# Two-layer transformer on eight cores: row maxima of the softmax in two halves, and identity matmuls ahead of and between the first group's maxima

## The chip, the cores and the metric

The kernel runs on all 8 NeuronCores of one Trainium2 chip, every core with the same program on its own share of the data. The metric is the device time of the slowest core in microseconds (us). There is no exchange between the cores, so a core's time is that of its own chain of work.

## The reference

Two pre-norm layers act on x of shape (2, 1024, 512), in float32. What matters here is the attention of layer 0; the rest is named for its place.

```python
x = x + attn0(layernorm(x))      # 32 query heads, 8 key/value heads, head size 16, rotary, causal softmax
x = x + layernorm(x) @ kernel + bias
x = x + linear_attn(layernorm(x))   # 32 heads of 128 with decay, a gate and an output projection
x = x + routed_lora_ffn(layernorm(x))

# attn0
scores = einsum('bqhd,bkhd->bhqk', xq, xk) / sqrt(HEAD_DIM)
scores = where(causal, scores, -inf)
probs = softmax(scores)
out = einsum('bhqk,bkhd->bqhd', probs, xv) @ Wo
```

Each core computes the rows of one quarter of one batch element, and for that the attention of the rows before them too: all 1024 positions of layer 0, all 32 heads.

## The kernel before, in words

**Stages.** A first block, `project_qkv`, normalizes x, transposes it, projects q, k and v on TensorE, applies the rotation and stores q and k in DRAM, each cut into three bf16 parts. A second block, `softmax_attend`, is the attention and the place of nearly the whole change. Between the two blocks all engines wait for each other. A third block holds the output projection, the first feed-forward and all of layer 1.

**Groups.** The attention goes through 8 groups (one key/value head and its 4 query heads, REP = 4). Query and key parts of a group lie stacked in `QT` and `KT`, 96 rows (STACK), in one of 3 slots (KEPT), loaded by SyncE (`load_group`, `load_heads`). Group 0 is loaded in two column halves, the second one, and then the last stores, in `finish_parts`.

**Row maxima.** For each group TensorE first computes all scores with queries in rows, in 22 pieces (`SLOTS`, here M0 to M21): M0 and M1 hold 4 heads of query tiles 0 and 1, M2 to M5 two heads of tiles 2 and 3, M6 to M21 one head of tiles 4 to 7. Each piece is a few matmuls (line 803) and a masking matmul per head (line 806) into one of two pairs of banks, `ps_s`. VectorE reduces it to maxima (line 763). Piece n may be written when piece n - 2 has been read (line 856, semaphore `s_read`). The 32 maxima per row of a group are cut into three bf16 parts by four small operations of VectorE (`max_parts`), transposed by TensorE (`turn_max`, line 869) through the same ring of two bank pairs, copied by VectorE to `mx_T` (line 774), and sent by a DMA of SyncE to rows 96 to 98 of `QT` (line 676). With them there, the second pass of scores subtracts the maximum inside the matmul.

**Second pass.** 9 units per group (`UNITS`), each 4 scores, one per head (`score`, line 827, 512 columns, two banks in turn), exponentiated by ScalarE (line 726), masked on the diagonal by GpSimd (line 704), then multiplied by V on TensorE (`values`, line 845). Units 0 and 1 have only queries of tiles 0 to 3, the first half. The first score of a group waits for the maxima's DMA (line 816). `keep` and `back` copy and transpose a finished group's result; `back` also uses the ring `ps_s`.

**Order.** All engines of the block follow one list, `ORDER`, sorted by due times that are written by hand: unit U is due at U, piece k of group g at 9 g + MAX_AT[k]. So group g + 1's maxima run between group g's scores. In steady state the list has, from the transposition on: T, M4, score, M5, two scores, V, score, M6, score, M7, V, M8, score, M9, two scores, M10, score, M11, V, where T is the previous group's `turn_max`. The 22 pieces of group 0 come first and alone; then M0 to M3 of group 1, T of group 0, M4, M5 and the first score. In the list before, the first 12 scores and one V lie ahead of M15 of group 1.

**Other work of the block.** Wo and the feed-forward kernel (1 MB each) are loaded to the room of the later result `O`, split by ScalarE (line 717, 8 copies) and GpSimd (line 695, 8 subtractions), all ahead of the first exponential and the first causal mask in those engines' programs. SyncE issues: second half of group 0, last stores, groups 1 and 2, both weights, and then per group the maxima's DMA, a later group's load and layer 1's first weights.

Of the kernel before, what the change touches and what calls it, by code (L numbers as in the profile page):

```python
# [24 lines left out]
P = 128  # L25
# [10 lines left out]
FILLER_WEIGHT = 1e-30  # L36

# [108 lines left out]
def project_qkv(nc, signals, banks, x_dram, w_dram, tables_dram, sign_dram, constants, row_weights_dram, X, V, KT,  # L146
# [7 lines left out]
    with ExitStack() as ctx:  # L154
# [77 lines left out]
        with nc.Block() as block:  # L232
# [259 lines left out]
            def _(pe):  # L492
# [20 lines left out]
                for n in range(BLOCKS):  # L513
                    for k in range(NT):
# [21 lines left out]
                        if k == 2:  # L536
                            turn_v(n)


def load_heads(sp, g, QT, KT, Q_dram, K_dram, q_in, k_in, cols=slice(0, SEQ)):  # L540
# [5 lines left out]
    for part, count in ((0, 3), (1, 2), (2, 1)):  # L546
# [4 lines left out]
        query = Q_dram[REP * g:REP * (g + 1), 0:HEAD_DIM * count, cols]  # L551
        sp.dma_start(QT[rows, slot, :, cols], query.rearrange("h r n -> r h n")).then_inc(q_in, 16)
# [3 lines left out]
def softmax_attend(nc, signals, pairs, finish_parts, late_stored, prefetch, load_first_turn, buf, E, V, O, QT, KT,  # L556
# [8 lines left out]
    with ExitStack() as ctx:  # L565
# [21 lines left out]
        TURN_AFTER = 4  # L587
        RING = E.shape[1]
        SCALE = HEAD_DIM ** -0.5
        MT = MAX_PARTS * REP * TILES  # L590
        STEPS = 4

        stream = []
# [15 lines left out]
        placed = [(NU * e[1] + (MAX_AT[e[2]] if e[0] == "max" else TURN_AT), 0, e) for e in stream]  # L609
        placed += [(U + AHEAD.get((U % NU, j), j / REP), 1, ("score", U, j)) for U in range(ALL) for j in range(REP)]  # L610
        placed += [(U + VALUES_AT[U % NU], 2, ("values", U)) for U in range(ALL)]
# [8 lines left out]
        mx_part = core.sb("att_max_part", [P, 2, MAX_PARTS, REP, TILES], BF16)  # L620
        mx_T = core.sb("att_max_T", [MT, 2, P], BF16)
# [34 lines left out]

        def max_rows(slot):
            return slot[0:MT, 0, 0:P // 2].bitcast(BF16)

# [5 lines left out]
        with nc.Block() as block:  # L665
            @block.sync
            def _(sp):
                finish_parts(sp)
                for g in range(1, KEPT):
                    load_group(sp, g)  # L670
                for n, (weight, _, _) in enumerate(prefetch):
                    sp.dma_start(w_raw[n][:, :, :], weight.rearrange("(c p) n -> p c n", p=P)
                                 ).then_inc(w_in[n], 16)
                for g in range(GROUPS):
                    sp.wait_ge(s_read, IN_S[("turn_max", g)] + 1)
                    sp.dma_start(QT[STACK:ROWS, g % KEPT, :, :].rearrange("m h (q n) -> m h q n", n=P),
# [14 lines left out]
            def _(pool):  # L691
# [6 lines left out]
                for U in range(ALL):  # L698
# [8 lines left out]
                    if U == ALL - 2 * NU:  # L707
                        sum_weights(pool, nc.gpsimd, buf, 0)
# [1670 lines left out]
```

## Time and profile before

| | |
|---|---|
| median of 3 runs | 1011.78 us (1011.09 to 1012.34) |
| the profiled execution | 1009.8 us |
| its span on the slowest core (core 0) | 1008.3 us, so 1.5 us lie around the span |
| spans of the 8 cores | 1006.0 to 1008.3 us |
| granted TensorE clock, mean | 0.971 to 0.976 |
| TensorE busy in the span | 953.6 us (95%) |

The profile gives each engine's instructions with start and duration in us from the span's start. Duration of a matmul is modelled and includes its pipeline; what one costs in a stream is the distance from its start to the next start. TensorE has two clock levels, 1.2 GHz (shown as 0.50) and 2.4 GHz (1.00). In this profile the first block reaches to about 72 us, the attention to about 344 us.

### The profile page before, as it was taken

Reading aid. Unit: us, or ns where it says so; the run is one execution under the profiler, and the core shown is the slowest. Engines: PE = TensorE matmul, PEld = TensorE weight load, DVE = VectorE, ACT = ScalarE, POOL = GpSimd, SP = SyncE. Lnnn points to the kernel's source line nnn. Section 1 sums busy time; section 2 is a strip of 40 time slices with the busy share of each in tenths; the row PEclk is TensorE's granted clock in tenths of the full one; section 3 lists DMA queues with packets and bytes.
Section 4 is the critical chain, followed back from the end, with each engine's and each line's share of the span. In section 5 each row is a group of like instructions: output and inputs, shape, how many; then the busy total and the mean of one; then the engine's idle time right before and its main releaser. Section 6 shows DMA issues by size and latency. Waiting matters only on the chain.

```text
span 1008.3 us, 17755 instructions; the slowest of 8 cores (1006.0 to 1008.3 us)
## 1 busy us (share of the span) xinstructions
PE 953.6 (95%) x6954; PEld 765.1 (76%) x6954; DVE 566.6 (56%) x954; ACT 533.8 (53%) x930; POOL 481.7 (48%) x435
## 2 busy tenths in 40 slices
PE   3969899999999899889999999999999999999998
PEld 2853344444443477889999999999999999999996
DVE  4569677777773167754445445544544544544524
ACT  4430777676678544835554554554455455455432
POOL 5430511111134442747657665765766666576440
PEclk9985799999999999999999999999999999999999
DMA  6138023113300000231342232133133213403200
GB/s 203 48 108 194 10 42 59 30 37 82 83 27 2 11 1 1 84 93 34 105 125 55 93 106 94 54 106 125 36 112 106 84 64 105 118 30 105 70 27 21
DMA packets 41385, 72.91 MB, mean 72 GB/s; under 512 B 5686, under 2 KB 10998, under 8 KB 41303
## 3 DMA queue, kind: packets, MB, share of 16 engines
q1 hardware_dynamic: 41303, 71.78, 24.9%
q8 instruction: 55, 0.90, 0.4%
q14 instruction: 27, 0.22, 0.1%
HBM read 67.11 MB, written 4.46 MB: 71 GB/s over the span
## 4 chain that ended last, share of the span: by engine, by line
PE 54%; DVE 5%; POOL 3%; ACT 2%; issue 1%; DVEq 0%; ACTq 0%
PE bank L1830 21%; PE bank L1807 13%; PE bank L1820 4%; PE bank L1918 4%; PE bank L1879 3%; POOL l_qg_lo L1026 2%; PE bank L1279 2%; PE bank L1908 1%; PE bank L1894 1%; PE bank L1905 1%; POOL l_prior_keys_values L1458 1%; PE bank L2122 1%; PE bank L1895 1%; PE bank L1906 1%; DVE l_partial_sums L1664 1%
## 5 line engine op out<-in xcount | busy, mean ns | idle before, releaser
L763 DVE TENSOR_REDUCE att_max<-bank 128x1 f32<-128x640 f32 (+7 forms) x176 | 176.2, 1027 | 48.2 <-PE bank L806 45.5
L726 ACT ACTIVATE att_exp<-bank 128x512 f32<-128x512 f32 x288 | 161.4, 598 | 60.8 <-PE bank L827 56.7
L704 POOL TENSOR_SCALAR_AFFINE_SELECT att_exp<-att_exp 128x512 f32<-128x512 f32 x64 | 41.0, 659 | 171.9 <-ACT att_exp L726 171.7
L1683 DVE TENSOR_TENSOR l_prior_keys_values<-l_prior_keys_values,l_k_scales 128x256 f32<-128x256 f32 x96 | 100.7, 1087 | 38.2 <-ACT l_prior_keys_values L1547 38.1
L803 PE MATMUL bank<-att_KT,att_QT 96*128 96x512 bf16 (+3 forms) x384 | 108.5, 364 | 11.0 <-PEq L232 7.5
L1026 POOL TENSOR_TENSOR l_qg_lo<-l_qg_raw,l_qg_hi 128x512 fp32r<-128x512 f32 x64 | 84.8, 1336 | 54.6 <-ACT l_qg_hi L1016 54.6
L827 PE MATMUL bank<-att_QT,att_KT 99*128 99x512 bf16 (+3 forms) x384 | 102.4, 334 | 8.7 <-DMA att_QT<-att_max_T 4.4
L1830 PE MATMUL bank<-l_kv_first_hi,l_rows 128*128 128x256 f32 x672 | 108.8, 284 | 0.0
L1830 PE MATMUL bank<-l_kv_second_hi,l_rows 128*128 128x256 f32 x672 | 108.0, 282 | 0.0
L1830 PEld LDWEIGHTS bank<-l_kv_first_hi,l_rows 128*128 128x128 f32 x672 | 92.0, 188 | 1.6
L1830 PEld LDWEIGHTS bank<-l_kv_second_hi,l_rows 128*128 128x128 f32 x672 | 91.4, 188 | 1.7 <-ACT l_kept_products L1531 1.1
L827 PEld LDWEIGHTS bank<-att_QT,att_KT 99*128 99x128 bf16 x384 | 31.3, 98 | 69.6 <-ACT att_exp L726 43.3
L1807 PE MATMUL bank<-l_own,l_qg_hi 128*128 128x256 f32 x512 | 76.5, 286 | 3.5 <-POOL l_qg_lo L1026 2.7
L1026 POOL TENSOR_TENSOR l_kv_first_lo<-l_kv_first_raw,l_kv_first_hi 128x512 fp32r<-128x512 f32 x36 | 45.5, 1295 | 69.2 <-DVE l_kv_first_sum_raw L1042 55.5
L845 PE MATMUL bank<-att_exp,V_columns 128*32 128x512 f32 (+3 forms) x768 | 76.6, 495 | 1.1 <-POOL att_exp L704 1.1
L803 PEld LDWEIGHTS bank<-att_KT,att_QT 96*128 96x128 bf16 x384 | 36.1, 104 | 49.2 <-DVE att_max L763 22.8
L1807 PEld LDWEIGHTS bank<-l_own,l_qg_hi 128*128 128x128 f32 x512 | 66.9, 191 | 6.2 <-POOL l_qg_lo L1026 6.2
L1538 ACT ACTIVATE l_prior_keys_values<-bank 128x256 f32<-128x256 f32 x48 | 18.4, 383 | 100.3 <-DVE l_prior_keys_values L1667 100.3
L1026 POOL TENSOR_TENSOR l_kv_second_lo<-l_kv_second_raw,l_kv_second_hi 128x512 fp32r<-128x512 f32 x32 | 40.2, 1287 | 51.2 <-DVE l_kv_second_sum_raw L1042 51.2
L1523 ACT ACT_TABLE_LOAD x32 | 41.1, 1283 | 44.5 <-PE bank L1807 44.4
L1531 ACT COPY l_kept_products<-bank 128x512 f32<-128x512 f32 x48 | 28.2, 587 | 56.7 <-PE bank L1830 56.7
L806 PE MATMUL bank<-mask_query_key,identity_bf 128*128 128x128 bf16 x256 | 58.1, 240 | 0.0
(281 smaller groups left out, 2079.8 us busy)
## 6 DMA issues: line engine op xcount, KB each, us to landing
l_qg_raw<-in_L_weights SPq DMA_DIRECT2D x64, 256.0 KB, 3.7
l_kv_first_raw<-in_L_weights SPq DMA_DIRECT2D x32, 256.0 KB, 4.3
l_decays<-in_decays SPq DMA_DIRECT2D x16, 512.0 KB, 5.7
l_out_raw<-in_L_weights SPq DMA_DIRECT2D x32, 256.0 KB, 2.9
l_kv_second_raw<-in_L_weights SPq DMA_DIRECT2D x32, 256.0 KB, 4.4
query_parts<-att_exp SPq DMA_DIRECT2D x24, 128.0 KB, 2.4
att_QT<-query_parts SPq DMA_DIRECT2D x7, 384.0 KB, 6.0
att_exp<-in_L_attn_qkv SPq DMA_DIRECT2D x7, 256.0 KB, 8.7
```

Source lines behind the costliest of these rows:

```text
L704: nc.gpsimd.affine_select(e, e, [[0, REP], [1, P]], ALU.is_ge, zero, base=0, channel_multiplier=-1).then_inc(causal, 1)
L726: nc.scalar.activation(E[:, U % RING, j, :], score_bank(i), ACT.Exp, scale=SCALE).then_inc(e_ready, 1)
L763: dve.tensor_reduce(mx[:, g % 2, heads[0]:heads[-1] + 1, q], columns(slot, q, len(heads), step), AX_X, ALU.max).then_inc(s_read, 1)
L803: mm = pe.matmul(flat[:, to + a:to + b], QT[0:STACK, g % KEPT, j, q * P:(q + 1) * P], KT[0:STACK, g % KEPT, a:b], start=True, stop=not dia ...
L806: mm = pe.matmul(flat[:, to + b - P:to + b], ident_b[:, :], mask_s[:, :], start=False, stop=True)
L827: mm = pe.matmul(score_bank(i)[:, a:b], KT[:, g % KEPT, key * P:(key + 1) * P], QT[:, g % KEPT, j, q * P:(q + count) * P], start=True, sto ...
L845: mm = pe.matmul(ps_oT[half][WIDE * j:WIDE * (j + 1), c:c + b - a], V[:, first:first + WIDE], E[:, U % RING, j, a:b], start=(key == 0), st ...
L1026: nc.gpsimd.tensor_tensor(lo, raw, hi, ALU.subtract).then_inc(buf.split_lo, 1)
L1523: nc.scalar.activation(to, ps_ring[BANK[g, what]].rearrange(shape[0], **shape[1]), func).then_inc(taken, 1)
L1683: ins = dve.tensor_tensor(keys, keys, buf.k_scales[:, HP * g:HP * g + HP, t:t + 1].broadcast_to([P, HP, P]), ALU.mult)
L1807: mm = pe.matmul(bank[:, WIDTH * h:WIDTH * (h + 1)], own_weight(g, what, weight, c, at + P * h, P), x[:, c, :], start=(k == 0), stop=(k == ...
L1830: mm = pe.matmul(to, x[:, i, rows, P * c:P * (c + 1)], weight[:, HALF * c:HALF * (c + 1)], start=(start and k == 0), stop=(stop and k == 3 ...
```

## The change

- The maxima of a group are turned and sent in two halves. Half 0 (query tiles 0 to 3, M0 to M5) is cut by VectorE behind M5 to M8, and its `turn_max` stands behind M10 of the same group; half 1 has the place of the old one (for group 0: behind M0 of group 1, with its four cutting steps done at once). Unit 0 waits for half 0 alone, unit 2 (`LOW_UNITS`) for half 1.
- Group 0: the eight scores of units 0 and 1 follow M13 to M20 of group 0, V of units 0 and 1 stand around M21. Scores of units 2 to 5 are due slightly earlier. The pieces of groups 1 to 3 are due later against the scores (`late`), less and less; from M12 of group 3 the list is the old one with the extra turn behind each M10.
- Identity matmuls (`keep_busy`): 30 (`PROJECTED_FILLERS`) after the last projection of the first block; 2 behind each of M0 to M12 of group 0, 1 behind M13 to M21, 2 behind M0 to M5 of group 1.
- SyncE: groups 1 and 2 and the weights are issued later: half 0's maxima first, then group 1, half 1's maxima, Wo, group 2, the feed-forward kernel. Queries of a group are loaded in two DMAs per part, not one, so a group takes 9 issues, not 6. `QT` is laid out by half.
- The 8 weight copies of ScalarE and 8 subtractions of GpSimd are spread over units 4 (`SPLIT_FROM`) to 11, one each behind a unit's last exponential and behind its mask.

```diff
@@ project_qkv, tensor
                         if k == 2:
                             turn_v(n)
+                pe.wait_ge(lo_done, TILES)
+                keep_busy(pe, ps_x[0], ident_f, PROJECTED_FILLERS)
@@ load_heads
-        query = Q_dram[REP * g:REP * (g + 1), 0:HEAD_DIM * count, cols]
-        sp.dma_start(QT[rows, slot, :, cols], query.rearrange("h r n -> r h n")).then_inc(q_in, 16)
+        for half in range(cols.start // BLOCK, cols.stop // BLOCK):
+            query = Q_dram[REP * g:REP * (g + 1), 0:HEAD_DIM * count, BLOCK * half:BLOCK * (half + 1)]
+            sp.dma_start(QT[rows, slot, half, :, :], query.rearrange("h r n -> r h n")).then_inc(q_in, 16)
@@ softmax_attend, the list
+        LOW_TURNED = LOW + STEPS
         for n in range(GROUPS + 1):
-            for i in range(NS if n < GROUPS else 0):
-                if n and i == TURN_AFTER:
-                    stream.append(("turn_max", n - 1))
-                stream.append(("max", n, i))
-        stream.append(("turn_max", GROUPS - 1))
+            for k in range(NS if n < GROUPS else 0):
+                if n and k == (1 if n == 1 else STEPS):
+                    stream.append(("turn_max", n - 1, 1))
+                stream.append(("max", n, k))
+                if k == LOW_TURNED:
+                    stream.append(("turn_max", n, 0))
+        stream.append(("turn_max", GROUPS - 1, 1))
+        FIRST_SCORES, FIRST_VALUES = 13, (20, 21)
+        def late(g, k):
+            return max(0, 2 - 0.8 * (g - 1 + max(k, 1) / NS)) if g else 0
@@ sync
-                for g in range(1, KEPT):
-                    load_group(sp, g)
-                for n, (weight, _, _) in enumerate(prefetch):
...
                 for g in range(GROUPS):
+                    load_maxima(g, 0)
+                    if g == 0:
+                        load_group(sp, 1)
+                    sp.wait_ge(max_in[g % KEPT], 32 * (g // KEPT) + 16)
+                    load_maxima(g, 1)
+                    if g == 0:
+                        for n, (weight, _, _) in enumerate(prefetch):
+                            if n:
+                                load_group(sp, 2)
+                            sp.dma_start(w_raw[n][:, :, :], weight.rearrange("(c p) n -> p c n", p=P)
+                                         ).then_inc(w_in[n], 16)
@@ gpsimd, in the loop over units, behind the mask
+                    if 0 <= U - SPLIT_FROM < KC * len(prefetch):
+                        n, c = divmod(U - SPLIT_FROM, KC)
+                        pool.wait_ge(w_split, KC * n + c + 1)
+                        nc.gpsimd.tensor_tensor(w_lo[:, c, :], w_raw[n][:, c, :], w_hi[:, c, :], ALU.subtract
+                                                ).then_inc(w_rest, 1)
@@ scalar, behind an exponential
+                        if j == REP - 1 and 0 <= U - SPLIT_FROM < KC * len(prefetch):
+                            n, c = divmod(U - SPLIT_FROM, KC)
+                            act.wait_ge(w_in[n], 16)
+                            nc.scalar.copy(prefetch[n][1][:, c, :], w_raw[n][:, c, :]).then_inc(w_split, 1)
@@ vector
+                        if LOW - 1 <= k < LOW - 1 + STEPS:
+                            max_parts(g, 0, k - LOW + 1)
                         if k == NS - 1:
-                            for step in range(1 if g + 1 < GROUPS else STEPS):
-                                max_parts(g, step)
+                            for step in range(1 if 0 < g < GROUPS - 1 else STEPS):
+                                max_parts(g, 1, step)
@@ tensor
-                    if u == 0 and j == 0:
-                        pe.wait_ge(max_in[g % KEPT], 16 * (g // KEPT + 1))
+                    if u in (0, LOW_UNITS) and j == 0:
+                        pe.wait_ge(max_in[g % KEPT], 32 * (g // KEPT) + (32 if u else 16))
...
                         scores_for_max(slot, g, k)
+                        if g == 0 or (g == 1 and k < LOW):
+                            keep_busy(pe, ps_oT[1], ident_f, 1 if g == 0 and k >= FIRST_SCORES else 2)
```

## Rows read from the trace of the kernel before

**Rows 1.** Windows: busy us of each engine, then TensorE's clock, DMA share, GB/s.
```profile
78.00:100.00 22.00, 19.75 (x72) 6.95 (x70) 20.24 (x23) 0.00 (x0) 0.00 (x0) 0.50 0.93 203
...
200.00:300.00 100.00, 97.31 (x777) 44.22 (x775) 78.33 (x97) 71.32 (x127) 21.57 (x31) 1.00 0.28 60
```

**Rows 2.** Windows of one us: where the granted clock falls, where it rises.
```profile
66.00:67.00 1.00, 0.00 (x0) 0.00 (x0) 1.00 (x2) 0.31 (x1) 0.00 (x0) 0.92 0.00 0
...
114.00:115.00 1.00, 1.00 (x8) 0.57 (x6) 0.84 (x2) 0.60 (x1) 0.12 (x1) 0.69 0.00 0
```

**Rows 3.** Timeline: last projection, last rotation, first maxima (start, us, engine).
```profile
63.51 1.10 PE L530 MATMUL bank<-qkv_xT_lo,qkv_w_hi 128*128 128x512 f32 x4
...
67.17 4.63 DVE L454 TENSOR_TENSOR att_exp<-rope_products,att_exp 128x512 bf16<-128x512 f32 x4
...
72.13 0.27 PE L803 MATMUL bank<-att_KT,att_QT 96*128 96x128 bf16 x1 [7.52 <-PEq L232]
...
73.18 0.69 DVE L763 TENSOR_REDUCE att_max<-bank 128x4 f32<-128x512 f32 x1 [1.37 <-PE bank L806]
```

**Rows 4.** The page's costliest groups: all 176 reductions of the maxima.
```profile
L763 DVE TENSOR_REDUCE att_max<-bank 128x1 f32<-128x640 f32 (+7 forms) x176 | 176.2, 1027 | 48.2 <-PE bank L806 45.5
```

**Rows 5.** Groups by form, VectorE, 72 to 330 us: M18 to M21, M14 to M17.
```profile
L763 DVE TENSOR_REDUCE att_max<-bank 128x1 f32<-128x1024 f32 x32 | 38.3, 1220 | 8.1 <-PE bank L806 8.0
L763 DVE TENSOR_REDUCE att_max<-bank 128x1 f32<-128x896 f32 x32 | 34.6, 1087 | 11.2 <-PE bank L806 11.0
```

**Rows 6.** Timeline from the end of group 0's maxima to the first exponential.
```profile
97.30 0.18 DVE L745 CAST att_max_part<-att_max 128x32 bf16<-128x32 f32 x1
...
102.06 0.21 DVE L774 COPY att_max_T<-bank 96x128 bf16<-96x128 bf16 x1
...
102.29 0.81 SPq L676 DMA_DIRECT2D att_QT<-att_max_T  x1
...
102.92 2.18 ACT L717 CAST wo_hi<-attention_out 128x512 fp32r<-128x512 f32 x4 [31.85 <-DMA attention_out<-in_L_attn_Wo]
...
106.03 0.61 PE L827 MATMUL bank<-att_QT,att_KT 99*128 99x512 bf16 x1 [1.52 <-DMA att_QT<-att_max_T]
...
107.74 1.28 ACT L726 ACT_TABLE_LOAD   x1
```

**Rows 7.** Timeline of SyncE: first issue of group 1, first of group 2.
```profile
80.05 0.73 SPq L549 DMA_DIRECT2D att_KT<-key_parts  x1
...
83.39 0.70 SPq L549 DMA_DIRECT2D att_KT<-key_parts  x1
```

**Rows 8.** Timeline: V of unit 0, a score, M15 of group 1.
```profile
116.71 1.07 PE L845 MATMUL bank<-att_exp,V_columns 128*32 128x512 f32 x8
...
117.71 0.39 PE L827 MATMUL bank<-att_QT,att_KT 99*128 99x512 bf16 x1
...
117.93 0.54 PE L803 MATMUL bank<-att_KT,att_QT 96*128 96x512 bf16 x2
```

**Rows 9.** Timeline of VectorE: turned maxima of groups 1 and 6.
```profile
134.23 0.22 DVE L774 COPY att_max_T<-bank 96x128 bf16<-96x128 bf16 x1 [0.55 <-PE bank L869]
...
284.51 0.22 DVE L774 COPY att_max_T<-bank 96x128 bf16<-96x128 bf16 x1 [0.55 <-PE bank L869]
```

**Rows 10.** Timeline, group 4: unit 27's first score; reductions M8 to M11; M10; M11.
```profile
197.43 0.39 PE L827 MATMUL bank<-att_QT,att_KT 99*128 99x512 bf16 x1 [0.50 <-DMA att_QT<-att_max_T]
...
200.17 3.51 DVE L763 TENSOR_REDUCE att_max<-bank 128x1 f32<-128x640 f32 x4 [0.42 <-PE bank L806]
...
201.27 0.49 PE L803 MATMUL bank<-att_KT,att_QT 96*128 96x512 bf16 x2
...
201.87 0.49 PE L803 MATMUL bank<-att_KT,att_QT 96*128 96x512 bf16 x2
```

**Rows 11.** Waits of TensorE, 115 to 310 us: total, times, longest.
```profile
PE bank L827 <- DMA att_QT<-att_max_T: 2.5, 6, 0.6
```

**Rows 12.** Timeline: 16 calls of the identity matmul late in the kernel (32 records).
```profile
987.29 3.73 PE L60 MATMUL bank<-identity_f 128*128 128x128 f32 x32
```

More of the change, by code:

```diff
@@ L608, in softmax_attend, with at @@
         KEEP_AT, BACK_AT = (7.21, 11.58), 12.22
[L609 to L611 removed]
+        FIRST_SCORES, FIRST_VALUES = 13, (20, 21)
+        def late(g, k):
+            return max(0, 2 - 0.8 * (g - 1 + max(k, 1) / NS)) if g else 0
+        def at(event):
+            if event[0] == "max":
+                _, g, k = event
+                return NU * g + MAX_AT[k] + late(g, k)
+            if event[0] == "turn_max":
+                _, g, half = event
+                if (g, half) == (0, 1):
+                    return at(("max", 1, 0)) + 0.01
+                return NU * g + TURN_AT + late(g + 1, STEPS) if half else at(("max", g, LOW_TURNED)) + 0.01
+            U = event[1]
+            if event[0] == "score":
+                if U < LOW_UNITS:
+                    return MAX_AT[FIRST_SCORES + REP * U + event[2]]
+                return U + AHEAD.get((U % NU, event[2]), event[2] / REP) - max(0, 6 - U) / 8
+            return MAX_AT[FIRST_VALUES[U]] if U < LOW_UNITS else U + VALUES_AT[U % NU]
+        placed = [(at(e), 0, e) for e in stream]
+        placed += [(at(e), 1, e) for e in (("score", U, j) for U in range(ALL) for j in range(REP))]
+        placed += [(at(e), 2, e) for e in (("values", U) for U in range(ALL))]
         for G in range(GROUPS):
@@ L655, in diagonals, with queries_in @@
             return sum(key == q for U in range(units) for key, q, _ in UNITS[U % NU])
+        def queries_in(g):
+            return 96 * (g // KEPT + 1) - (0 if g % KEPT else 48)
         def max_rows(slot):
@@ L713, in _ @@
             def _(act):
-                for n, (_, w_hi, _) in enumerate(prefetch):
-                    act.wait_ge(w_in[n], 16)
-                    for c in range(KC):
-                        nc.scalar.copy(w_hi[:, c, :], w_raw[n][:, c, :]).then_inc(w_split, 1)
                 act.wait_ge(late_stored, 16 * LATE_STORES)
@@ L736, in _, with max_parts @@
             def _(dve):
-                def max_parts(g, step):
-                    slot, base = g % 2, STEPS * g
-                    m, rest, part = mx[:, slot, :, :], mx_rest[:, slot, :, :], mx_part[:, slot, :, :, :]
+                def max_parts(g, half, step):
+                    slot, base = g % 2, STEPS * (2 * g + half)
+                    m, rest = (of[:, slot, :, HALF * half:HALF * (half + 1)] for of in (mx, mx_rest))
+                    part = mx_part[:, slot, half, :, :, :]
                     if step == 0:
-                        dve.wait_ge(s_read, IN_S[("max", g, NS - 1)] + 1)
+                        dve.wait_ge(s_read, IN_S[("max", g, NS - 1 if half else LOW - 1)] + 1)
                         if g >= 2:
-                            dve.wait_ge(s_ready, IN_S[("turn_max", g - 2)] + 1)
+                            dve.wait_ge(s_ready, IN_S[("turn_max", g - 2, half)] + 1)
                         dve.tensor_copy(part[:, 0, :, :], m).then_inc(max_step, 1)
```

60 lines of the change are left out of this document (31 added, 29 removed).

## The prediction

> **What bounds the kernel now.** I read the page first, then windows, to see where the attention leaves TensorE short. From 200 to 300 us TensorE is busy 97.3 of 100 us, VectorE 78, ScalarE 71 [rows 1]: TensorE is the bound, and one group takes (284.51 - 134.23) / 5 = 30.06 us [rows 9]. From 78 to 100 us it is another engine: VectorE is busy 20.2 of 22 us, ScalarE and GpSimd do nothing, and TensorE shows 19.8 only because it runs at 0.50, its 1.2 GHz level [rows 1]. The windows of one us say when that began and ended: the last projection matmul ends at 64.6, VectorE goes on with the rotation to 67.17 + 4.63 = 71.8, only then does the block end and M0 start at 72.13 [rows 3]; the clock falls near 67 and rises near 114.4 [rows 2]. The timeline of what follows shows a chain: group 0's maxima read by 97.3, turned and copied at 102.27, their DMA landed at 106.03, the first score then [rows 6]. ScalarE waits for Wo until 102.9, makes eight copies of some 0.55 us and loads its table at 107.74. So some 40 us of the attention pass at other limits than TensorE's, and only what shortens these or adds to the 30 us groups counts. The last two views are one steady period [rows 10] and TensorE's waits [rows 11].
>
> **The start, part by part.** Work moved into the stretch of group 0's maxima is nearly free, for VectorE sets its length.
> 1. The 30 identity matmuls: 32 records take 3.73 us [rows 12], and a call leaves two, so (3.73 - 0.28) / 31 x 2 = 0.22 us per call, 6.7 us in all. They run from 64.6 to 71.3 and end 0.8 us ahead of the block's end. Cost nothing; the rotation covers them. At half clock they would end near 78 and cost 6 us; they keep the clock they start at, so I exclude that.
> 2. With the clock at 1.00 the eight matmuls ahead of the first reduction take 0.4 us less: it starts at 72.8, not 73.18.
> 3. All reductions of a group take VectorE 176.2 / 8 = 22.0 us [rows 4], M14 to M17 4 x 1.09 and M18 to M21 4 x 1.22 of it [rows 5], M11 to M13 about 0.95 each, so M0 to M10 about 10.1. Between them: M1 waits 0.35 (two identity matmuls and its own 0.64 lie between), four cutting steps of 0.18 or less [rows 6], 0.7. M10 is read at 84.0, the turned half copied at 84.2. The DMA took 106.03 - 102.27 = 3.8 us before [rows 6]; it lands at 88.0. VectorE has M11 to M13 until 87.2, TensorE nothing until the score at 88.0, M14 is ready for reading at 88.8: VectorE loses 1.6 us (bounds 0 and 3). V of unit 0 holds M21 up by 0.2. M21 is read at 72.8 + 22.0 + 0.35 + 0.7 + 0.2 + 1.6 + 0.2 = 97.85, against 97.3 before. TensorE has in each of these slots a piece (0.43 to 0.48 at full clock), a score and an identity matmul (0.22 each), under the 1.09 to 1.22 of VectorE. So the identity matmuls cost nothing here either.
> 4. Four cutting steps of half 1 in a row: 0.9. Then M0 of group 1 (0.7), a wait of 0.85 for M1, which may not be written before M0 is read. Of the 22.0 us, M0 to M13 make 22.0 - 9.0 = 13.0; with another 0.7 of steps, a copy 0.2 and the ring's gap at M11 0.55, M13 is read and M15 starts at 97.85 + 0.9 + 0.85 + 13.0 + 0.7 + 0.2 + 0.55 = 114.05. Group 1 must have landed for M0 at about 98: its six issues took 83.39 - 80.05 = 3.3 us before [rows 7], nine take some 5, from 85.1 to 90; eight us are left for the landing, so nothing is waited for. Half 1's DMA, from 99.7, is in at 103.5; its first reader stands behind M5, near 105.
> 5. In the kernel before M15 started at 117.93 [rows 8]: 3.9 us later, with 12 scores and one V done where now 19 and two are. A score is 117.93 - 117.71 = 0.22 us, a V 117.71 - 116.71 = 1.0 [rows 8], so 7 x 0.22 + 1.0 = 2.5. **Ahead at this point: 3.9 + 2.5 = 6.4 us** (bounds 4.5 and 8).
>
> **What the groups then give back or gain.**
> 6. The first score's wait for the maxima is gone: half 0 is sent 20 us ahead. It was 2.5 us in 6 groups by the records, 0.57 in group 4 from the end of V at 196.86 to 197.43 [rows 10, 11]. 7 groups x 0.5 = 3.5 us gained.
> 7. The turn of half 0 is one more tenant of the ring, placed right behind M10. The piece behind it, M11, may now be written only when M10 is read; before, when M9 was. In group 4 M8 to M11 are reduced back to back from 200.17 to 203.68 [rows 10]: M10 is read at 203.68 - 0.95 = 202.7, and a cutting step in between makes it 202.9. M11 started at 201.87. TensorE has only one score to put between, and V and all else stand behind M11 in its program. So 1.05 us lost per group, in groups 2 to 7 (group 1's is in item 4): 6.3 us lost. That VectorE has slack elsewhere doesn't help, for its next waits are for TensorE. Bounds: 0.5 each, if the pieces run that much earlier against VectorE, and 1.3.
> 8. The eight copies of 0.55 us move between exponentials, ScalarE being 71% busy; a score waits for the exponential two before it. If ScalarE's idle time takes them, 0; if each delays TensorE in full, 4.4. In the stretch of group 4 one of two such places would hold TensorE up by 0.45 and one by nothing; 1.5 in all. GpSimd's 1.24 us subtractions sit behind masks that V wants only a unit later: nothing; its queue holds only the next unit's mask, and the last subtraction is due for `back` of group 0 at about the time it ends.
> 9. In groups 1 to 3 the pieces come closer together, 22 in 8.2 units' time, not 9, which needs 22.0 + some 3 us of VectorE's small work in about 28: now and then TensorE waits. 1.0 lost (0 to 3).
> 10. SyncE's three more issues per group (0.42 each) delay the later group's load by 1.3 us, 20 us ahead of its use; nothing.
>
> **Sum:** 6.4 + 3.5 - 6.3 - 1.5 - 1.0 = 1.1 us gained. The profiled execution took 1009.8 us (its span 1008.3 and 1.5 around it), 2.0 under the median of 1011.78; it becomes 1008.7, and on the median's scale 1010.7. What follows the attention is a chain from its end and moves along. This is within 0.2% (2.0 us), about what a measurement of this kernel tells from no change.
>
> **The clock.** In group 0's stretch TensorE will be busy some 75 to 90% of the time at full level. In the tail and the steady groups the level stays at 1.00, in group 0's it stayed at 0.50 for 47 us even at 90% busy [rows 1, 2]. The Trainium skill, TensorE: Matmul & The Clock Gate, "HAM oscillation", says that idle gaps between bursts make the gate close again; by it the wait of item 3, 2.1 us in which TensorE has nothing, is the one risky place. The row agrees that idleness closes it: matmuls ended at 64.6 and the level fell at about 67.
>
> **Rivals.**
> *A, the ring wait is mostly absorbed (28%).* TensorE reaches M10 a little earlier once the maxima's wait is gone, and some scores behind it would have waited for ScalarE anyway; then 0.7 per group, and the copies and the closer pieces cost nothing. 6.4 + 3.5 - 4.2 = 5.7 gained, 1006.1. For it: TensorE still waits on ScalarE in the steady groups, 30.06 us against some 27 of work. Against it: after V, ScalarE has run dry, so those waits follow TensorE's own order and move along.
> *B, the copies on ScalarE decide (18%).* Each delays the score and the mask behind it in full, 8 x 0.55 = 4.4, not 1.5: 1.8 lost, 1013.6. It ends slower than before from 0.33 us per copy on. For it: one place of group 4 shows it; against it: ScalarE's idle share.
> *C, the clock falls in the wait of item 3 (10%).* Then M14 to M21 run at 0.50: piece, score and identity matmul take 1.75 us per slot, not VectorE's 1.15, 8 x 0.6 = 4.8 us until it is back: 3.7 lost, 1015.5. The identity matmuls then do not do what they are for. For it: the fall 2.4 us after the last matmul; against it: the gap is shorter.
> *Forecast (44%)*, 1010.7, with a range of its own from 1008.7 to 1012.7.
>
> **How the numbers follow.** Faster by over 0.2% (below 1009.8): all of A and a quarter of the forecast's case, 0.38. Slower (above 1013.8): C, and the part of B and of the forecast's case in which the ring's 1.3 us is reached as well, 0.26. The rest, 0.36. The range 1005.5 to 1015.0 takes in A, B and most of the bounds of items 5 and 7; C's far side is left out.
>
> **What would show it.** Clock 1.00 from 20 to 130 us; first reduction near 72.8; turned half 0 copied near 84.2, its first score near 88; M21 of group 0 read near 98; M15 of group 1 near 114 (item 5). Distance between turned second halves of later groups 30.6 us, not 30.06 (items 6 and 7), with a VectorE wait of 0.7 to 1 us ahead of M11. A period of 30.1 or less would prove item 7 wrong and A right; a fall of the clock near 88 would prove C; waits of scores on ScalarE in units 4 to 12 longer by over 3 us together would prove B.

## The result, and the profile after

The changed kernel takes 1015.32 us (median of 20 runs), the kernel before 1011.32 (20 runs); the ratio is 1.0044, 95% interval 1.0032 to 1.0057. It is slower by 0.44%, 4.4 us by the ratio (the medians differ by 4.0), where 1.1 us gained was forecast; the time lies just above the range. In some executions, and in three of the four batches of experiments below in all of them, some cores ran at a lower clock: the ratios leave out the executions that this slowed clearly, and positions and spans of those three batches are read from cores 0, 1, 4 and 5, which kept their clock.

The page of the slowest core (core 1, span 1013.9 us): TensorE's busy time, the granted clock in 40 slices, and the reductions, which answer to [rows 4].

```profile
PE 964.0 (95%) x7116; PEld 780.9 (77%) x7116; DVE 572.9 (57%) x994; ACT 533.6 (53%) x930; POOL 481.9 (48%) x435
...
PEclk9999999999999999999999999999999999999999
...
L809 DVE TENSOR_REDUCE att_max<-bank 128x1 f32<-128x640 f32 (+7 forms) x176 | 176.4, 1026 | 45.5 <-PE bank L859 43.9
```

The same line of the kernel before:

```profile
PEclk9985799999999999999999999999999999999999
```

The dip of the third to fifth slice is gone; VectorE's reductions cost what they did. Averaged over the cores, the output projection starts at 348.3 us, before at 344.6; from there to the end both take the same (663.3 and 663.1). The loss is all in the attention.

Timeline of the changed kernel's core 1, from the 30 identity matmuls to M15 of group 1 (start, us, engine). It answers to [rows 3, 6, 8].

```profile
64.62 6.86 PE L61 MATMUL bank<-identity_f 128*128 128x128 f32 x60
...
72.98 0.69 DVE L809 TENSOR_REDUCE att_max<-bank 128x4 f32<-128x512 f32 x1 [0.99 <-PE bank L859]
...
83.66 0.21 DVE L822 COPY att_max_T<-bank 48x128 bf16<-48x128 bf16 x1
...
84.39 4.81 DVE L809 TENSOR_REDUCE att_max<-bank 128x1 f32<-128x768 f32 x5 [0.53 <-PE bank L859]
...
86.25 0.39 PE L880 MATMUL bank<-att_QT,att_KT 99*128 99x512 bf16 x1
...
95.60 1.22 DVE L809 TENSOR_REDUCE att_max<-bank 128x1 f32<-128x1024 f32 x1 [0.58 <-PE bank L859]
...
112.35 0.54 PE L856 MATMUL bank<-att_KT,att_QT 96*128 96x512 bf16 x2
```

The start does more than was forecast. Its lead is what item 5 counts: the time by which the changed kernel reaches a place earlier, and the scores (0.22 us) and V (1.0 us) that it has done beyond the other. The first score stands at 86.25 with no wait ahead of it, not at 88.0, and VectorE runs five reductions back to back across that place. M15 of group 1 starts at 112.35 (112.16 when both kernels are set to the same first maxima), so the lead is 117.93 - 112.16 + 2.5 = 8.3 us, not 6.4.

Windows of the changed kernel's core 1. The clock is 1.00 where it was 0.50 before [rows 1, 2], but falls once, near 172 us; this was so on four of the eight cores (0, 1, 4, 7) and cost 1.5 us there (T2 to T3, below, 32.76 and not 31.27).

```profile
90.00:114.00 24.00, 22.24 (x169) 12.79 (x167) 21.87 (x32) 9.80 (x18) 3.08 (x5) 1.00 0.56 123
...
171.00:172.00 1.00, 0.69 (x4) 0.30 (x5) 0.92 (x2) 0.42 (x1) 0.00 (x0) 1.00 0.90 150
172.00:173.00 1.00, 1.00 (x11) 0.38 (x13) 0.56 (x1) 0.17 (x1) 0.00 (x0) 0.74 1.08 213
...
175.00:176.00 1.00, 1.00 (x6) 0.61 (x5) 0.49 (x1) 0.42 (x2) 0.00 (x0) 0.56 0.21 53
```

The turned second halves on core 2, one of the four cores whose clock did not fall; they answer to [rows 9]. T1 means the copy of group 1's second half, and so on.

```profile
128.93 0.22 DVE L822 COPY att_max_T<-bank 48x128 bf16<-48x128 bf16 x1 [0.74 <-PE bank L924]
...
161.85 0.22 DVE L822 COPY att_max_T<-bank 48x128 bf16<-48x128 bf16 x1 [0.51 <-PE bank L924]
...
193.12 0.22 DVE L822 COPY att_max_T<-bank 48x128 bf16<-48x128 bf16 x1 [0.68 <-PE bank L924]
...
223.98 0.22 DVE L822 COPY att_max_T<-bank 48x128 bf16<-48x128 bf16 x1 [0.68 <-PE bank L924]
...
315.53 0.22 DVE L822 COPY att_max_T<-bank 48x128 bf16<-48x128 bf16 x1 [3.70 <-PE bank L924]
```

The steady distance is 223.98 - 193.12 = 30.86 us (30.6 forecast, 30.06 before); over T3 to T7 it is 122.41, before 119.64, so 0.69 lost per group. The kernel before is read here on core 0, its slowest; against the mean of its cores (119.24 for T3 to T7) the leads below are smaller by 0.5 us at T1 and 0.9 at T7. But T1 to T2 takes 32.92, before 29.86, and contains 33 scores and 8 V, not 36 and 9. With the work weighed as in item 5, the lead was 8.3 us at M15, 6.1 at T1, 1.3 at T2, -0.2 at T3, -2.9 at T7. The largest drop, 4.8 us, is in the one period from T1 to T2.

### The profile page after: what moved, and what is told of

It reads as the page before. It is cut to its first block, busy times and chain, and to the rows that moved or that the text cites. A ratio compares the mean times of both kernels' runs of the same rounds, so it can differ in the third digit from the quotient of the medians.

```text
span 1013.9 us, 18185 instructions; the slowest of 8 cores (1009.4 to 1013.9 us)
## 1 busy us (share of the span) xinstructions
PE 964.0 (95%) x7116; PEld 780.9 (77%) x7116; DVE 572.9 (57%) x994; ACT 533.6 (53%) x930; POOL 481.9 (48%) x435
## 4 chain that ended last, share of the span: by engine, by line
PE 54%; DVE 5%; POOL 3%; ACT 2%; issue 1%; DVEq 0%; ACTq 0%
PE bank L1885 21%; PE bank L1862 13%; PE bank L1875 4%; PE bank L1973 4%; PE bank L1934 3%; POOL l_qg_lo L1081 2%; PE bank L1334 2%; PE bank L1963 1%; PE bank L1949 1%; PE bank L1960 1%; POOL l_prior_keys_values L1513 1%; PE bank L2177 1%; PE bank L1950 1%; PE bank L1961 1%; DVE l_partial_sums L1719 1%
## 5 line engine op out<-in xcount | busy, mean ns | idle before, releaser
L856 PE MATMUL bank<-att_KT,att_QT 96*128 96x512 bf16 (+3 forms) x384 | 96.3, 328 | 6.0 <-DVE att_max L809 4.7
L856 PEld LDWEIGHTS bank<-att_KT,att_QT 96*128 96x128 bf16 x384 | 33.9, 98 | 39.8 <-DVE att_max L809 21.2
L859 PE MATMUL bank<-mask_query_key,identity_bf 128*128 128x128 bf16 x256 | 52.6, 220 | 0.0
```

The lines of the kernel that those rows point to most:

```text
L856: mm = pe.matmul(flat[:, to + a:to + b], queries(g, j, q, 1)[0:STACK, :], KT[0:STACK, g % KEPT, a:b], start=True, stop=not diagonal)
L859: mm = pe.matmul(flat[:, to + b - P:to + b], ident_b[:, :], mask_s[:, :], start=False, stop=True)
```

## The experiments

Each ratio is to the kernel before in the same batch; medians of different batches are not comparable, ratios are. Distances are between turned second halves, T0 to T7.

### First batch

**turn_moved**, the turn of half 0 behind M11 in groups 1 to 7:

```diff
-                return NU * g + TURN_AT + late(g + 1, STEPS) if half else at(("max", g, LOW_TURNED)) + 0.01
+                if half:
+                    return NU * g + TURN_AT + late(g + 1, STEPS)
+                return at(("max", g, LOW_TURNED + 1)) + 0.04 if g else at(("max", g, LOW_TURNED)) + 0.01
```

> For groups 1 to 7 the turn of the first half stands behind M11 and the V that follows it, not right behind M10 (group 0 keeps its place). If the ring wait of M11 is what lengthened the steady groups (30.6 predicted, 30.86 us seen against 30.06 before), their period falls to 29.7 to 30.0 us, below the kernel before, since the wait for the maxima's DMA stays gone; over groups 1 to 7 that is 6 to 7 us in all, and the fall of the clock near 172 us on four cores, behind the same wait in group 2, goes too, 1.5 us more: about 1007 to 1009. Rival: the wait moves to the next piece or the extra cutting steps are what costs; then the period stays over 30.5 and the time over 1013.

Measured: ratio 0.999 (0.9962 to 1.0018), spans 1005.6 to 1007.4. Around the turn of group 4, first the changed kernel (core 2), then this one (core 0); it answers to [rows 10]:

```profile
230.39 1.82 DVE L809 TENSOR_REDUCE att_max<-bank 128x1 f32<-128x640 f32 x2
...
230.67 0.49 PE L856 MATMUL bank<-att_KT,att_QT 96*128 96x512 bf16 x2
...
231.26 0.24 PE L924 MATMUL bank<-identity_bf,att_max_part 128*48 128x128 bf16 x1
231.43 0.11 PEld L880 LDWEIGHTS bank<-att_QT,att_KT 99*128 99x128 bf16 x2
231.43 0.39 PE L880 MATMUL bank<-att_QT,att_KT 99*128 99x384 bf16 x2
...
232.27 0.50 PE L856 MATMUL bank<-att_KT,att_QT 96*128 96x512 bf16 x2 [0.45 <-DVE att_max L809]
...
232.76 1.07 PE L898 MATMUL bank<-att_exp,V_columns 128*32 128x384 f32 x16
```

```profile
230.80 1.07 PE L900 MATMUL bank<-att_exp,V_columns 128*32 128x384 f32 x16
231.80 0.24 PE L926 MATMUL bank<-identity_bf,att_max_part 128*48 128x128 bf16 x1
231.97 0.39 PE L882 MATMUL bank<-att_QT,att_KT 99*128 99x384 bf16 x2
...
232.20 0.49 PE L858 MATMUL bank<-att_KT,att_QT 96*128 96x512 bf16 x2
```

In the changed kernel M11 waits 0.45 us for M10's reduction, as item 7 said, with V behind it. Moved by one piece, the turn stands behind V and nothing waits. The steady distance is 253.05 - 223.03 = 30.02 and T3 to T7 119.07, 3.34 less in four groups: the turn's place costs 0.84 us per group (1.05 forecast). But from T1 to T2 this kernel takes 33.19, 0.27 more than the changed one: there the moved turn gives nothing. So the ratio comes to 1010.3 us on the scale of 1011.32, not to the 1007 to 1009 expected.

**slow_late**, the pieces of more groups late (`late` falls by 0.3 per group, not 0.8), and **turn_late**, both edits:

```diff
-            return max(0, 2 - 0.8 * (g - 1 + max(k, 1) / NS)) if g else 0
+            return max(0, 2 - 0.3 * (g - 1 + max(k, 1) / NS)) if g else 0
```

> The pieces of groups 1 to 7 lose their delay against the scores slowly (0.3 units per group, not 0.8), so that no group has its 22 pieces in less than 8.7 units' time. If the closer pieces of groups 1 to 3 cost the time between M15 of group 1 and the second turn of group 3, that stretch becomes shorter by 2 to 4 us and the kernel with it, about 1012. Rival: the weight copies or the ring wait are the cost there; then the change is under 1 us, or for the worse since the delay reaches into groups 4 to 6.

> Both edits together. If both costs are real and separate, their gains add: 1004 to 1007. If the closer pieces only cost because of the ring wait, it equals the moved turn alone.

Measured: 1.0102 (1.0064 to 1.014) and 1.007 (1.0039 to 1.0101). Both came out slower where a gain was expected. With the pieces spread more widely T0 to T7 grows from 220.0 to 225.2 on core 0, and behind T3, where the changed kernel is hardly late any more and this one still is, a period takes up to 33.19 us with 35 scores and 9 V in it (T5 to T6), against 30.86 with 36 and 9. So it is not mainly how close the pieces of groups 1 to 3 stand that costs, as item 9 had it. What is left is where they stand against the scores and V. In turn_late the moved turn gives 0.9 us from T0 to T7 (225.2 to 224.3) and no more.

**small_split**: ScalarE copies and GpSimd subtracts 16 of 512 columns of each weight piece; the rest of both parts is zero, so the projections behind the attention are computed with most of the weights left out.

```diff
-nc.scalar.copy(prefetch[n][1][:, c, :], w_raw[n][:, c, :])
+nc.scalar.copy(prefetch[n][1][:, c, 0:16], w_raw[n][:, c, 0:16])
-nc.gpsimd.tensor_tensor(w_lo[:, c, :], w_raw[n][:, c, :], w_hi[:, c, :], ALU.subtract
+nc.gpsimd.tensor_tensor(w_lo[:, c, 0:16], w_raw[n][:, c, 0:16], w_hi[:, c, 0:16], ALU.subtract
```

> The eight weight copies of ScalarE and the eight subtractions of GpSimd do 16 of 512 columns each (the rest of the split weights is set to zero ahead, so the output is not the reference's); their waits and places stay. If these copies delay scores and masks in units 4 to 12, up to 4.4 us come back (1011); if ScalarE's idle time takes them, under 1 us.

Measured: 1.0017 (0.9991 to 1.0043). T0 to T1 takes 31.14 us, 0.72 less than in the changed kernel, T1 to T2 0.1 less. M15 of group 1 and T1, core 1:

```profile
111.04 0.54 PE L859 MATMUL bank<-att_KT,att_QT 96*128 96x512 bf16 x2
...
128.22 0.22 DVE L825 COPY att_max_T<-bank 48x128 bf16<-48x128 bf16 x1 [0.68 <-PE bank L927]
```

That is 17.2 us, in the changed kernel 17.9 (112.35 to 130.23): the 0.7 lies behind M15. The weights' work costs 0.8 us as the changed kernel stands (item 8: 1.5). The clock still falls near 170, now on all eight cores.

### Second batch

**no_late** (`late` returns 0), **no_late_turn** (that and the moved turn):

```diff
-            return max(0, 2 - 0.8 * (g - 1 + max(k, 1) / NS)) if g else 0
+            return 0
```

> The pieces of groups 1 to 3 are no longer due late against the scores: from group 1's M12 on the list has the steady pattern, and M0 to M11 of group 1 run without scores between. slow_late, in which the lateness reaches further, became slower, so the theory now is that every group whose pieces are out of step with scores and V loses 1 to 4 us (in the changed kernel 3.8 us between the second turns of groups 1 and 2). Then the second turn of group 3 comes 3 to 5 us earlier than in the changed kernel and the time is 1010 to 1012. Rival: what is lost there is the price of closer pieces or of the copies; then the stretch with 12 pieces and no scores costs as much as it gives, and the time stays near 1015.

> The same with the first half's turn behind M11 and V, as in turn_moved. The turn gave 3.3 us in groups 4 to 7 there; in step it should give some 0.8 us in each of groups 1 to 7. By the theory of steps and ring: 1003 to 1006, faster than both kernels. By the rival: near 1009, as turn_moved.

Measured: 1.0029 (1.0017 to 1.0042) and 0.9989 (0.9979 to 0.9998). T1 to T2 falls to 32.13 with 36 scores and 9 V in it, not 33 and 8: 0.79 + 3 x 0.22 + 1.0 = 2.4 us back. Both times are above what was expected (1010 to 1012, and 1003 to 1006), for the clock now falls between 106 and 113 us, where M6 to M11 of group 1 have no identity matmuls with them, and T0 to T1 grows to some 32.9 us; in_step_fill, below, takes this fall away.

**before_fill**, the kernel before with the identity matmuls of the change and nothing else:

```diff
+                pe.wait_ge(lo_done, TILES)
+                keep_busy(pe, ps_x[0], ident_f, PROJECTED_FILLERS)
...
                         scores_for_max(slot, g, k)
+                        if g == 0 or (g == 1 and k < 6):
+                            keep_busy(pe, ps_oT[1], ident_f, 1 if g == 0 and k >= 13 else 2)
```

> The kernel before, with the identity matmuls alone: 30 after the last projection, 2 or 1 behind each piece of group 0 and 2 behind M0 to M5 of group 1; nothing else of the change. The clock should stay at 1.00. If what the clock cost was group 0's reductions waiting for slow pieces and the half-speed work from 106 to 114.4 us, it gives 1.5 to 4 us (1007.5 to 1010). Rival: VectorE, the DMA of the maxima and ScalarE's copies set this stretch, and it gives under 1 us.

Measured: 1.0 (0.9991 to 1.0009). Its core 2, timeline, then windows:

```profile
97.88 0.81 SPq L679 DMA_DIRECT2D att_QT<-att_max_T  x1
...
105.09 0.61 PE L830 MATMUL bank<-att_QT,att_KT 99*128 99x512 bf16 x1 [5.03 <-DMA att_QT<-att_max_T]
```

```profile
70.00:100.00 30.00, 27.47 (x211) 20.48 (x209) 27.53 (x35) 0.14 (x1) 0.00 (x0) 1.00 0.79 177
...
102.00:114.00 12.00, 8.14 (x32) 4.02 (x33) 5.12 (x6) 9.60 (x16) 10.47 (x9) 0.50 0.03 10
```

Its maxima are issued at 97.88, 4.4 us earlier than in [rows 6]; the score starts 7.2 us after the issue, before 3.7. The small DMA stands behind the weights' 2 MB: ScalarE begins to copy the second weight at 104.71, when it has landed, and the score follows at 105.09; on all eight cores the score starts 0.4 to 0.6 us after that copy does. While TensorE waits, the clock is lost, and with it the gain: the rival of this run came true. The identity matmuls are worth nothing without the rest of the change. That the new order of SyncE's issues is what lets the early half pay is likely by this, but no run has the early half with the old order.

**no_fill30** (without the 30) and, in the third batch, **no_slot_fill** (without those behind the pieces):

```diff
-PROJECTED_FILLERS = 30
+PROJECTED_FILLERS = 0
```

```diff
-                        if g == 0 or (g == 1 and k < LOW):
-                            keep_busy(pe, ps_oT[1], ident_f, 1 if g == 0 and k >= FIRST_SCORES else 2)
```

> The changed kernel without the 30 identity matmuls behind the last projection, the others kept. If the ones between the pieces bring the clock back by themselves within a few us, it costs 0 to 2 us; if the stretch stays at 0.50 as in the kernel before, pieces and identity matmuls at half speed exceed VectorE's time and it costs 5 us or more.

> The changed kernel without the identity matmuls between the pieces, the 30 ahead kept. If group 0's pieces alone don't hold the clock, it falls within group 0's stretch and the time rises by 2 to 4 us; if they do hold it, nothing changes, or some tenths are gained in groups 0 and 1.

Measured: 1.0057 (1.0043 to 1.0071) and 1.0054 (1.0033 to 1.0075); against the changed kernel's 1.0044 each is 1 us more, less than the intervals resolve. In the trace, counted from M0 of group 0 and as a mean of the cores, T0 comes 2.0 us later without the 30 and 0.7 us later without the others. One window of each, core 0:

```profile
68.00:75.00 7.00, 3.54 (x22) 3.27 (x23) 3.81 (x5) 1.24 (x2) 1.75 (x2) 0.54 0.42 115
```

```profile
77.00:90.00 13.00, 10.64 (x40) 4.30 (x41) 11.00 (x17) 3.13 (x5) 0.00 (x0) 0.61 0.50 114
```

Without the 30 the clock falls between 66 and 69, as the core may be, and is back by 77, while the other identity matmuls run; without those, it falls between 77 and 90 with TensorE 10.64 of 13 us busy.

### Third batch

**const_late**: every piece of groups 1 to 7 one unit late, so that the steady groups have one unchanging pattern with the same work, out of step with the scores.

```diff
-            return max(0, 2 - 0.8 * (g - 1 + max(k, 1) / NS)) if g else 0
+            return 1 if g else 0
```

> The changed kernel with every piece of groups 1 to 7 due exactly one unit later than in the steady pattern: the same work per group, no closer pieces, but each piece beside other scores and another V than in the old list. If being out of step costs by itself, the distance between turns of later groups rises from 30.86 to 31.5 us or more and the time to over 1018. Rival: only density costs; then the distance stays at 30.9.

Measured: 1.0089 (1.0054 to 1.0124). Turned second halves of core 0, then TensorE's waits from 200 to 320 us (total, times, longest):

```profile
225.85 0.22 DVE L822 COPY att_max_T<-bank 48x128 bf16<-48x128 bf16 x1 [1.07 <-PE bank L924]
...
258.38 0.22 DVE L822 COPY att_max_T<-bank 48x128 bf16<-48x128 bf16 x1 [1.07 <-PE bank L924]
```

```profile
PE bank L880 <- ACT att_exp L767: 3.4, 10, 0.5
PE bank L856 <- DVE att_max L809: 2.4, 6, 0.5
PE bank L934 <- DVE att_max L809: 0.9, 4, 0.2
PE bank L924 <- DVE att_max L809: 0.7, 1, 0.7
```

The distance is 32.53 us, not 30.86, with the same instructions at even spacing. One unit out of step costs 1.67 us per group. In the changed kernel the same stretch has 1.6 us of waits for ScalarE and 1.8 for VectorE; here 3.4 and 4.0. That is 0.9 us per group there and 2.0 here, so the listed waits hold 1.1 of the 1.67.

**in_step_fill**: no lateness, the moved turn, and identity matmuls of group 1 as far as M11.

```diff
-            return max(0, 2 - 0.8 * (g - 1 + max(k, 1) / NS)) if g else 0
+            return 0
...
-                        if g == 0 or (g == 1 and k < LOW):
+                        if g == 0 or (g == 1 and k < 2 * LOW):
```

> no_late_turn with two identity matmuls behind M6 to M11 of group 1 as well, where its clock fell to 0.50 for some 7 us (106 to 113). If that fall costs what half speed costs there, the clock stays at 1.00 and 1 to 2 us come back: 1007.5 to 1009, faster than both kernels. Rival: VectorE covers the slow pieces; then it equals no_late_turn, 1010.

Measured: 0.9953 (0.9927 to 0.998). The clock stays at 1.00 in the attention, and the kernel beats both, the one before by 0.47%.

**in_step_small**, no_late_turn with the small copies and subtractions of small_split (the same weights left out):

> no_late_turn with the weight copies of ScalarE and the subtractions of GpSimd cut to 16 of 512 columns (rest zeroed, output not the reference's). Between the second turns of groups 1 and 2 no_late_turn takes 31.45 us against 30.0 later. If the copies and subtractions make the difference, this distance falls to 30.1 and the time by 1.5 to 2.5 us; if not, both stay.

Measured: 0.9958 (0.9935 to 0.9982). T1 to T2 takes 30.02 us, in no_late_turn 31.43: in step the weights' work costs 1.4 us in that period.

### Fourth batch

Each with the clock held up as in in_step_fill: a repeat of it, and then **in_step_only** (the turn left behind M10), **turn_only_fill** (`late` left in) and **in_step_sub16** (GpSimd alone subtracts 16 columns; correction terms of the weights are left out).

> The changed kernel with late() = 0, the turn of half 0 behind M11 in groups 1 to 7, and identity matmuls in the slots of group 1 as far as M11. A repeat of the version that beat both kernels, on another chip. Theory (three separate losses: pieces out of step 1.67 us per group while it lasts, the ring wait 0.84 per group, a clock fall of 1.5 us): ratio 0.995 again, clock 1.00 from 20 us on, turned second halves 30.0 us apart from group 1 to group 7. Rival (its gain came from the state of that chip): 0.998 to 1.000.

> As in_step_fill2, but with the turn left behind M10 in every group, as the change has it: lateness alone taken away, clock held up. Theory (losses add): six groups with 0.84 us of ring wait each, 5.0 us more than in_step_fill2, so about 1011.5 us, ratio 1.000, steady distance 30.86. Rival (the two losses share the same waits): within 3 us of in_step_fill2, 0.998 or less.

> As in_step_fill2, but with late() as the change has it: the turn alone moved, clock held up. Theory: 0.999 as turn_moved had, so some 3.5 us above in_step_fill2, all of it between M15 of group 1 and the turned second half of group 3 (sum of its three periods 93.5 to 95, in_step_fill2 91.5 or less). Rival (the loss of groups 1 to 3 was the clock fall, which this does not have): 0.996.

> As in_step_fill2, with GpSimd subtracting 16 of 512 columns of each weight piece (w_lo is otherwise zero, so the output projection lacks part of its correction terms); ScalarE still copies all columns. Theory (half of the loss left in group 1 to 2 is VectorE's small steps, longer while GpSimd subtracts): T1.1 to T2.1 falls from 31.4 or so to 30.7, ratio 0.0007 below in_step_fill2. Rival (ScalarE's copies make it all): no difference in that distance over 0.2 us.

| | ratio | T0 to T1 | T1 to T2 | T2 to T3 | T3 to T7 |
|---|---|---|---|---|---|
| changed kernel (core 2) | 1.0044 | 31.86 | 32.92 | 31.27 | 122.41 |
| turn_moved (core 0) | 0.999 | 31.85 | 33.19 | 30.57 | 119.07 |
| turn_only_fill (core 4) | 1.0014 (0.9992 to 1.0036) | 32.81 | 33.19 | 30.57 | 119.08 |
| in_step_only (core 4) | 1.0023 (1.0006 to 1.0041) | 31.48 | 32.13 | 30.86 | 122.42 |
| in_step_fill2 (core 4) | 0.9955 (0.9927 to 0.9982) | 31.03 | 31.43 | 30.03 | 119.08 |
| in_step_sub16 (core 4) | 0.9965 (0.9948 to 0.9982) | 31.03 | 30.53 | 30.02 | 119.08 |

in_step_fill2's own rows (core 4), turned second halves:

```profile
128.68 0.22 DVE L824 COPY att_max_T<-bank 48x128 bf16<-48x128 bf16 x1
...
160.11 0.22 DVE L824 COPY att_max_T<-bank 48x128 bf16<-48x128 bf16 x1 [0.68 <-PE bank L926]
...
190.14 0.22 DVE L824 COPY att_max_T<-bank 48x128 bf16<-48x128 bf16 x1 [0.68 <-PE bank L926]
```

The gain repeats on another chip. From T0 to T7 in_step_only takes 216.89 us and in_step_fill2 211.57: 5.3 for the turn, 5.0 expected. Its ratio came out 0.0023 higher than expected, 2 us that the attention does not show. turn_only_fill takes 215.65: lateness costs 4.1 us with the moved turn when both kernels have the twelve identity matmuls behind M6 to M11 of group 1, and 3.1 when only the one in step has them (turn_moved, 214.68). With the turn at M10 there is only this second comparison: 96.05 us from T0 to T3 in the changed kernel, 94.47 in in_step_only, 1.6. So in groups 1 to 3 the two losses overlap, by 1.5 us. turn_only_fill also took longer than expected, 96.57 us for these three periods and not 95 or less. in_step_sub16 has T1 to T2 0.9 us shorter, which was its theory; its ratio does not resolve one us.

## Why the prediction was wrong

**What held.** The mechanism of items 1 to 4: 6.86 us of identity matmuls against 6.7, first reduction 72.98 against 72.8, turned half 83.66 against 84.2, M21 read at 96.8 against 97.85, M15 at 112.2 against 114.05. (Item 4 takes 9.0 us for M14 to M21, where its own rows give 4 x 1.09 + 4 x 1.22 = 9.24.) The 1.6 us that VectorE was to lose at the first score were not lost, for the DMA had landed by 86.25; rival C had no gap to act in there. Item 5's lead was 8.3, not 6.4. Item 7's mechanism stood where it was put, at 0.84 us per group and not 1.05. Item 10 holds: none of TensorE's waits listed for the steady groups is for a DMA. The 30 identity matmuls are worth 2.0 us up to T0 in the trace and end ahead of the block's end, as item 1 said.

**What failed: item 9, and what it took for the cause.** It priced groups 1 to 3 by how close the pieces stand, 1.0 us (0 to 3). Their place against scores and V is what costs (slow_late, const_late). The order in each steady group lets nearly every piece, score and V find its bank read and its exponential done; lateness breaks that. const_late has it alone: 1.67 us per group. From T1 to T2, 4.8 us of lead are lost. Lateness taken out alone gives 2.4 of them back (no_late). The turn moved alone gives nothing there, and the weights' work taken out alone 0.1. Once the lateness is gone, the turn gives 0.7 more (32.13 against 31.43) and the weights' work 1.4 (31.43 against 30.02, in_step_small), and what is left is the period of the kernel before (29.86). These parts hold in this order of taking out alone. Between T2 and T3 lateness costs 0.6 more: 31.27 with 35 scores against 30.86 with 36.

**Item 8 was short of a mechanism.** It gave ScalarE's copies 1.5 us and GpSimd's subtractions nothing. In the changed kernel both together cost 0.8. In step they cost 1.4 in T1 to T2, and 0.9 of that are the subtractions (31.43 against 30.53). Timeline of the changed kernel, core 2, then of in_step_fill2 and of in_step_sub16 (core 4 of each):

```profile
125.93 0.95 DVE L809 TENSOR_REDUCE att_max<-bank 128x2 f32<-128x768 f32 x1
125.96 1.27 POOL L750 TENSOR_TENSOR wo_lo<-attention_out,wo_hi 128x512 fp32r<-128x512 f32 x1
126.80 0.46 DVE L797 TENSOR_TENSOR att_max_part<-att_max_rest,att_max_part 128x16 bf16<-128x16 f32 x1
...
133.43 1.27 POOL L750 TENSOR_TENSOR ffn_lo<-attention_out,ffn_hi 128x512 fp32r<-128x512 f32 x1
133.83 0.90 DVE L797 TENSOR_TENSOR att_max_rest<-att_max,att_max_part 128x16 f32<-128x16 f32 x1
```

```profile
132.84 1.27 POOL L752 TENSOR_TENSOR ffn_lo<-attention_out,ffn_hi 128x512 fp32r<-128x512 f32 x1
...
133.26 0.89 DVE L799 TENSOR_TENSOR att_max_rest<-att_max,att_max_part 128x16 f32<-128x16 f32 x1
...
145.28 0.36 DVE L835 RECIPROCAL att_o_den<-bank 128x32 f32<-128x32 f32 x1 [1.08 <-POOL ffn_lo L752]
```

```profile
133.02 0.17 DVE L801 TENSOR_TENSOR att_max_rest<-att_max,att_max_part 128x16 f32<-128x16 f32 x1
...
143.62 0.36 DVE L837 RECIPROCAL att_o_den<-bank 128x32 f32<-128x32 f32 x1
```

Two things are seen. A cutting step of 0.17 us that starts inside a subtraction ends when the subtraction ends: 126.80 + 0.46 = 127.26 against 125.96 + 1.27 = 127.23, 134.73 against 134.70, 134.15 against 134.11. With short subtractions it is 0.17 again. And in in_step_fill2 VectorE waits 1.08 us ahead of `back` of group 0 for the last subtraction, the place that item 8 called "at about the time it ends"; in the changed kernel this wait is 0.28 us (143.37, core 2). The Trainium skill, SBUF — State Buffer, "Who interferes with whom", says that a VectorE instruction with two SBUF inputs contends with a GpSimd instruction that reads SBUF, and that the port pair they share is locked by one at a time; the trace agrees in these three pairs.

**Item 6 was too high.** The wait for the maxima's DMA is gone, 1.8 us between 200 and 320 us, some 0.45 per group. But with the turn out of the way (turn_moved) T3 to T7 takes 119.07 us against 119.64 before on core 0 and 119.24 as the mean of its cores: 0.14 or 0.04 gained per group, not 0.5. The second turning matmul takes 0.17 of TensorE (231.26 to 231.43), a term that no item had, and the waits for ScalarE between 200 and 320 us grow from 1.0 to 1.6, 0.15 per group.

**The clock.** Rival C's event came, but elsewhere: near 172 us, on four cores, right behind the wait of M11 in group 2's ring, for 1.5 us. It fell near 170 on all eight cores of small_split too, on one of no_slot_fill and on none of no_fill30, near 106 to 113 in no_late and no_late_turn, and nowhere in the attention of turn_moved or in_step_fill2. Why equal programs fall on some cores and not on others these runs do not tell. The Trainium skill, TensorE: Matmul & The Clock Gate, "HAM oscillation", has it that idle gaps between bursts make the gate close again; before_fill agrees in the plainest form, a wait of 5.03 us up to 105.09 and 0.50 from 102 to 114.

**Rivals A and B.** A fell with the steady distance: 30.86, where it needed 30.1 or less. B asked for 4.4 us from the copies; all the weights' work together costs 0.8 in the changed kernel, and in step 1.4 from T1 to T2.

**The sum.** At the attention's end 343.5 was forecast (344.6 - 1.1) and 348.3 measured, 4.8 us more: a lead 1.9 us better at M15, then 0.6 more lost from T3 to T7 (4 x 0.14), 0.75 for the clock as a mean over the cores, and 5.4 more between M15 and T3. There the lead falls by 2.2 + 4.8 + 1.5 = 8.5 us; 3.1 were forecast (items 8 and 9, and 0.6 of the ring). Taken out in the order above, what lies behind T1 is lateness 2.4 + 0.6 (1.0 forecast), items 6 and 7 together 0.7 + 0.8 (2.1 less 1.5, 0.6, forecast), the weights 1.4 (1.5). So the terms that were too small are item 9 by 2.0 us and items 6 and 7 together by 1.5 from M15 to T7. The lateness also puts more work ahead of T1 (lead 6.1 us against 4.4 in in_step_only), so that its net cost over T0 to T3 is 1.6.

Open stays most of the stretch from M15 to T1, 2.2 us of lead that nothing forecast: 17.9 us with 18 scores and 5 V, before 16.3 with 21 and 5. small_split gives 0.7 of it back, so that much is the weights' work. The other 1.5 are neither the turn's place (turn_moved has 17.9 too) nor, by item 5's weights, the lateness: the kernels in step take 17.1 with 20 and 4, 2.0 lost, and in_step_sub16, almost without the subtractions, takes the same. TensorE waits there 0.8 us for ScalarE and 0.3 for VectorE on core 2 of the changed kernel, before not at all. Part of it may be that item 5's weights, 0.22 and 1.0 us for work done early, are more than such work gives back. That is not shown.

## What to carry to other kernels

A hand-tuned order is tuned as a phase: before a stream of work is shifted against another, look at which waits are absent only because of the present order, and price a shift as that many more waits for as long as it lasts. Put a new tenant of a ring of two where a long operation that does not need the ring stands ahead of the next tenant. Small work "in idle time" of one engine is not free if it holds another engine's small steps or is waited for by a later one.

## What the runs showed that was not expected

- VectorE's steps of 0.17 us last until the end of a GpSimd subtraction of 1.27 us that they start in; a reduction out of a bank that ran beside one kept its 0.95 us (125.93).
- A 24 KB DMA behind 2 MB of weights (before_fill): 7.2 us from its issue to the first use. The changed kernel's 12 KB DMA ahead of them had landed 2.35 us after its issue at the latest (83.90 to 86.25 on core 1).
- Identity matmuls between group 0's pieces, where VectorE is the bound, did not delay T0: it comes later without them, as the clock falls. Behind group 0 they are not free: twelve more calls in group 1, 2.6 us of TensorE at 0.22 each, cost 0.96 us (turn_only_fill against turn_moved, T0 to T1).
